# Attention values held back by one slot and multiplied together with the next slot's

### What is the reference?

```python
qkv = (x @ w_qkv).reshape(B, S, 3, H, D)          # B=1, S=2048, H=16, D=32
q, k, v = (qkv[:, :, 0], qkv[:, :, 1], qkv[:, :, 2])
q = _unit_norm(q)
k = _unit_norm(k)
...                                               # rotation of the even heads
logits = jnp.einsum('bshd,bthd->bhst', q, k) * q_gain[None, :, None, None]
causal = jnp.tril(jnp.ones((S, S), dtype=bool))
logits = jnp.where(causal[None, None], logits, jnp.finfo(logits.dtype).min)
attn = jax.nn.softmax(logits, axis=-1)
y = jnp.einsum('bhst,bthd->bshd', attn, v).reshape(B, S, Dm)
return y @ w_out
```

### What does the change do?

After a projection in one of the slots 1, 3, 5, 9, 11, 33 and 37 TensorE leaves out the values of the slot before, and goes on to the next slot's scores. In that next slot, after its own scores, projection and turn, it multiplies the values that were left out, and right behind them its own. A group holds only where a projection really lies in the slot: group 0 in 9, 11, 33 and 37, groups 1 and 2 in all seven, and group 3 in 1, 3, 5, 9 and 11, which makes 23 places. Everything that the other engines do, all waits and all tables are as before.

```diff
+HELD = {1, 3, 5, 9, 11, 33, 37}
+
+
+def held(g, slot):
+
+    return slot in HELD and any(True for _ in work_at(PROJECT, slot, g))
...
                         pe_project(*work)
                     for work in work_at(TURN, slot, g):
                         pe_turn(*work)
+                    if held(g, slot):
+                        continue
+                    if slot and held(g, slot - 1):
+                        pe_values(g, slot - 2)
                     if slot or later(g):
                         pe_values(g if slot else g - 1, (slot - 1) % SLOTS)
```

### What did one profiled run look like?

The page is one execution under the profiler, slowest core; times in us unless marked ns, Lnnn a source line. Parts: engine busy times, 40 slices in busy tenths (PEclk is TensorE's granted clock), DMA queues, the critical chain, the costliest instruction groups (busy, mean ns, idle before and its releaser), DMA issues.

```text
span 1075.0 us, 17822 instructions
## 1 busy us (share of the span) xinstructions
PE 1041.2 (97%) x6107; PEld 744.7 (69%) x6108; DVE 624.9 (58%) x1095; ACT 543.7 (51%) x900; POOL 390.5 (36%) x322
## 2 busy tenths in 40 slices
PE   7799999999999999999999999999999999999996
PEld 7554656645666456653377677688999999998785
DVE  5578694896848868487779464322222222223776
ACT  4377776687767877678836521123233223321213
POOL 1232132321324312223343056665364666424421
PEclk9799999999999999999999999999999999999999
DMA  6545424463353623437074016573344543313443
GB/s 197 159 126 139 146 81 117 127 177 97 100 147 95 181 70 98 119 108 225 1 239 134 1 65 256 182 244 109 127 151 157 159 159 107 133 53 116 119 129 118
DMA packets 99473, 141.58 MB, mean 132 GB/s; under 512 B 8464, under 2 KB 52240, under 8 KB 99408
## 3 DMA queue, kind: packets, MB, share of 16 engines
q1 hardware_dynamic: 83040, 103.22, 32.3%
q10 hardware_dynamic: 11088, 20.19, 5.4%
q0 software_dynamic: 5280, 17.31, 4.9%
HBM read 84.59 MB, written 56.10 MB: 131 GB/s over the span
## 4 chain that ended last, share of the span: by engine, by line
PE 85%; ACT 6%; DVE 6%; issue 2%; POOL 1%; DMA 0%; ACTq 0%; SPq 0%; DVEq 0%
PE scores L630 14%; PE scores L1483 13%; PE bank L1447 11%; PE bank L1533 10%; PE scores L704 8%; PE bank L618 8%; PE bank L751 5%; ACT probs L1626 5%; PE scores L529 4%; PE bank L1530 4%; PE scores L1447 2%; PE scores L646 2%; DVE x L1120 1%; PE bank L1461 1%; PE scores L595 1%
## 5 line engine op out<-in xcount | busy, mean ns | idle before, releaser
L1626 ACT ACTIVATE probs<-scores,shift_now 128x1024 f32<-128x1024 f32 (+3 forms) x296 | 273.7, 975 | 86.0 <-PE scores L1483 67.8
L1751 DVE TENSOR_TENSOR key_sum<-key_sum,probs 128x2048 f32<-128x2048 f32 (+1 forms) x96 | 204.5, 2130 | 53.9 <-PE bank L1533 18.8
L1483 PEld LDWEIGHTS scores<-q_stack,k_stack 96*128 96x128 f32 x640 | 105.4, 192 | 141.5 <-ACT probs L1626 71.8
L1483 PE MATMUL scores<-q_stack,k_stack 96*128 96x512 f32 (+3 forms) x640 | 189.9, 407 | 6.1 <-ACT probs L1626 3.3
L1533 PE MATMUL bank<-probs,v_sb 128*32 128x512 f32 (+3 forms) x1184 | 136.7, 534 | 0.0
L630 PE MATMUL scores<-ffn_w,xt_h 128*128 (+1 forms) x608 | 127.5, 331 | 0.2 <-issue 0.2
L1217 POOL TENSOR_TENSOR ffn_w<-raw,ones 128x1408 fp32r<-128x1408 f32 (+4 forms) x36 | 72.1, 2013 | 113.5 <-PE bank L618 98.2
L630 PEld LDWEIGHTS scores<-ffn_w,xt_h 128*128 128x128 f32 x608 | 99.6, 189 | 9.0 <-issue 6.9
L1009 DVE TENSOR_TENSOR ht_l<-scores,ht_h 128x256 fp32r<-128x256 f32 x39 | 16.6, 425 | 147.0 <-ACT ht_h L833 147.0
L1512 POOL TENSOR_SCALAR_AFFINE_SELECT probs<-probs 128x512 f32<-128x512 f32 x40 | 41.6, 1042 | 152.4 <-ACT probs L1626 152.3
L1221 POOL TENSOR_TENSOR ffn_w<-raw,ffn_w 128x1408 fp32r<-128x1408 f32 (+3 forms) x35 | 90.0, 2583 | 2.1
(11 more groups left out here) (250 smaller groups left out, 1813.3 us busy)
## 6 DMA issues: line engine op xcount, KB each, us to landing
q_stack<-turn_scratch SPq DMA_DIRECT2D x48, 256.0 KB, 4.0
k_stack<-turn_scratch SPq DMA_DIRECT2D x48, 256.0 KB, 4.3
x_sorted<-zeros SPq DMA_DIRECT2D x39, 256.0 KB, 4.0
y_sorted<-y_tile ACTq DMA_DIRECT2D x39, 256.0 KB, 2.4
x_tile<-x_sorted ACTq DMA_DIRECT2D x37, 256.0 KB, 2.7
turn_scratch<-turned_h SPq DMA_DIRECT2D x32, 256.0 KB, 2.0
turn_scratch<-turned_l SPq DMA_DIRECT2D x32, 256.0 KB, 2.0
raw<-w_gate SPq DMA_DIRECT2D x8, 704.0 KB, 5.4
```

The lines of the kernel that those rows point to most:

```text
L1483: mm = nc.tensor.matmul(scores[:, p, hh, lo:CH], k_stack[0:3 * HD, h, j * P:(j + 1) * P], q_stack[0:3 * HD, i % 2, h, lo:CH], start=True, ...
L1626: nc.scalar.activation(exponents(g, slot)[:, 2 * p:2 * p + 2, lo:CH], scores[:, p, :, lo:CH], ACT.Exp, bias=shift_now[:, p:p + 1]).then_in ...
L1751: nc.vector.tensor_tensor(key_sum[:, :, lo:CH], key_sum[:, :, lo:CH], probs[:, slot % 4, :, lo:CH], ALU.add).then_inc(sum_dve, 1)
```

### How long did it take before?

| what | value |
|---|---|
| median of 3 runs | 1075.4 us |
| the profiled execution's own time | 1076.79 us |
| its span | 1075.0 us |
| PE busy (matmul) | 1041.2 us, 97% |
| PEld busy (weight load) | 744.7 us, 69% |
| DVE busy | 624.9 us, 58% |
| ACT busy | 543.7 us, 51% |
| POOL busy | 390.5 us, 36% |
| scores, L1483, PE | 189.9 us in 640 matmuls |
| values, L1533, PE | 136.7 us in 1184 matmuls |
| exponents, L1626, ACT | 273.7 us in 296 |
| chain that ended last | PE 85%, ACT 6%, DVE 6%, issue 2%, POOL 1% |
| mean granted TensorE clock | 0.992 |

### Faster or slower?

The edit hardly moved the run time (-0.32%).

The changed kernel took 1072.3 us (median of 9 runs, 1071.25 to 1073.28), the kernel before 1075.91 us (9 runs, 1074.2 to 1076.3). The ratio is 0.9968, 95% interval 0.996 to 0.9976: 3.6 us faster. The forecast was 1071.2 us, a gain of 4.2 us.

The account below looks back on a forecast made before the run. The prediction took TensorE's nearly gapless stream in attention as the bound. Switches 4.1, exponent waits 1.2 and 0.3, less 1.4 us of copy stalls, gave 4.2 us saved: 1071.2 us, range 1067.8 to 1074.3 us.

Parts of the forecast that it names:

- TensorE's own stream sets the pace in attention: In attention TensorE has hardly a gap, so its stream sets the pace; everything after attention follows TensorE.
- Each place saves 0.18 us of switches: At 23 held places, smooth projection to scores and values to values save 0.09 + 0.09 us each, 4.1 us in all.
- The wait for exponents in slot 7 vanishes in three groups: Slot 7's second half of scores no longer waits some 0.4 us for ScalarE's exponents: about 1.2 us; slot 12 maybe 0.3.
- The next projection waits for ScalarE's copies of the one before it: After slots 1 and 9, another projection into the same bank stalls an estimated 0.2 us at seven places, 1.4 us lost.
- Exponent buffers and step ends have room of more than a slot: Claimed exponent buffers and step ends have more than a slot of room; no term for them in the sum.

### Why the prediction came close, and which of its terms were off

The time lay in the range, but the closeness of 4.2 us forecast to 3.6 us measured is in good part luck: the saving of each place was put at half of its true size, and waits for two transfers and for the causal mask were not in the sum. In what follows a place is a slot whose values are held back and multiplied next to those of the following slot; the four groups of heads, 0 to 3, have 40 slots each, and a slot takes one block of 128 keys against one step of 512 queries. Wide matmuls have 128 columns of weights (projection, turn, scores), narrow ones 32 (values and softmax sums). All times are for the whole change unless said otherwise.

The main cause, shown: fewer changes between wide and narrow matmuls. A held block of values next to the following block leaves two such changes instead of four in two slots. Where nothing waits, the stretch from the projection's last pass to the scores two slots on went from 4.76 to 4.42 us. With the held values put between the two halves of the next scores, four changes again, it was 4.76 us, and that kernel (held in slots 5, 11 and 37) took 1073.64 us against 1071.51 us with the blocks side by side and 1075.67 us before. From 40 to 540 us the traces have 318 changes of width before, 272 with the whole change, 298 with slots 5, 11 and 37 held, and 318 again with these blocks split. So 0.34 us a place, about 0.17 us for each change of width. The Trainium skill, TensorEngine Tiling (Array Packing), section Key Properties, says: "Changing tiling mode (not just tile) drains the TensorE". The trace agrees in kind: time is lost at each change from 128 to 32 columns or back, and none at projection to scores. The weight loads show one part of it. Behind a block of their own width the scores' first weights load 0.17 us ahead of the matmul (316.54, matmul at 316.71); at a change of width they load as the matmul starts (320.44, matmul at 320.44):

```profile
316.54 0.82 PEld L1491 LDWEIGHTS scores<-q_stack,k_stack 96*128 96x128 f32 x4
317.72 0.16 PEld L1538 LDWEIGHTS bank<-probs,ones 128*32 128x32 f32 x8 [0.36 <-issue]
...
320.44 0.19 PEld L1491 LDWEIGHTS scores<-q_stack,k_stack 96*128 96x128 f32 x1 [0.84 <-issue]
```

In the kernel before this is so, to 0.02 us, at 309 of the 318 changes. Whether the late load is all of the cost, or the array has to empty as well, no run separates.

- TensorE's own stream sets the pace in attention: right. Of 4.5 us between the profiled spans 4.1 arose there.
- Each place saves 0.18 us of switches, 4.1 us in 23 places: the mechanism was right, the size half of the true one. The forecast counted 0.09 us for the projection's last pass (seen: 0.10, 0.69 against 0.79 us) and 0.09 us for values ahead of values (seen: 0.11, 0.86 against 0.97 us). It missed that the scores in between get shorter too, 1.02 us between projection and values against 1.13 between two blocks of values, and that a block of values behind values is 0.03 us shorter than one behind scores. With 0.34 us, 23 places make 7.8 us.
- The wait for exponents in slot 7 vanishes in three groups, 1.2 us, and slot 13's gives 0.3 us (the forecast had it at slot 12): right in kind. Slot 7 gave 0.4 us in two groups; the third had no such wait before. Slot 13 gave 0.22 us in each of four. Together 1.7 us for 1.5.
- The next projection waits for ScalarE's copies of the one before it, 0.2 us at seven places, 1.4 us: right in kind, somewhat small. The weight loads show exactly seven such waits of 0.3 to 0.4 us, part of it hidden; slots 1 and 2 keep 0.05 and slots 9 and 10 keep 0.11 of the 0.34 us, so 0.29 and 0.23 us are lost, 1.8 us in all.
- "Exponent buffers and step ends have room of more than a slot": this step failed: the sum had nothing for a transfer at the start of a step, nor for the mask. The first scores of the step at slot 4 need a transfer that had landed only 0.41, 0.44 and 0.85 us earlier. They now start at the landing, and in group 2, where a store took 3.4 instead of 2.0 us, 1.2 us late. Slots 3 and 4 cost 1.0 us in sum instead of saving 1.0. The first scores of the step at slot 12 waited 0.35 us for their transfer in one group and now start at the landing in three. And values at slot 34 met GpSimd's causal mask, 0.29 us in three groups, 0.9 us. The exponent buffers cost TensorE nothing, but their room shrank: ScalarE's waits for VectorE to free one grew from 2.4 to 5.4 us in all, the longest from 0.4 to 1.4 us.

The account: 7.8 + 1.7 saved, 1.8 (copies), 2.0 (slots 3 and 4), 0.9 (mask) and some 0.8 (slots 11 and 12) lost, leaves 4.0 us against 4.1 read in the trace. The places split cleanly: with slots 5, 11 and 37 held alone the kernel took 1071.51 us, as fast as the whole change to within its interval; with slots 1, 3, 9 and 33 alone 1076.45 us, no gain.

Leaving slot 3 out (1071.74 us) did not cure the late scores in group 2, which still waited 1.25 us. In the three traces where that store is slow, one packet of 16 KB and 1.3 to 1.5 us from the queue for instructions lies in the two stores of the turned queries; in the other three it lies ahead of them, and the store takes 2.0 us. What stays open: whether the packet alone makes the store late (no run isolates it), why the packet falls there with slots 1, 9 and 33 held, and whose instructions it brings.

### What carries over to other kernels?

Where a full TensorE alternates between matmuls of different array width, count the changes of width and put blocks of one width next to each other; price a pair from the start of a block to the start of the next, with the stretch on both sides of the pair, since the neighbour's price changes too. Before moving work away from between a producer and its reader, list everything that the moved work covered (copies out of a shared bank, a mask, a transfer) with its slack in the trace: places where the slack is under what is moved give some or all of the gain back. Here the 13 places of that kind could be left out without loss: 1071.51 us with the other ten alone, 1072.3 us with all 23.

### What did the runs show of the hardware?

- A change between 128-column and 32-column matmuls costs about 0.17 us here, the mean of both directions, at a granted clock of 1.00. From 128-row projection to 96-row scores, both with 128 columns, there is no such cost: 0.69 us for a pass that takes 0.70 before a turn.
- A block of four scores of 512 columns holds TensorE 1.13 us between two narrow blocks, 1.01 to 1.05 us with a narrow block on one side. Behind a wait for a transfer it takes 1.12 to 1.14 us, though a wide block is ahead of it.
- The second of two 256 KB stores took 3.2 to 3.8 us instead of 2.0 to 2.1 us in the six cases (group 2 ahead of slot 4, group 0 ahead of slot 12) where a 16 KB packet of the instruction queue, 1.1 to 1.7 us long, began within 0.2 us of its issue, and in none of the six where the packet lay elsewhere. Changing the order of TensorE's work alone moved the two into or out of each other's way.
